# Down's sixteen products dealt as 3, 3, 3, 3, 4 over five slots, and GpSimd's masking products moved to the head of their slot

### Which function is being tuned?

```python
q, k, v = rope(x @ Wq.T), rope(x @ Wk.T), x @ Wv.T         # 32 heads, 8 key heads, head size 8
attn = softmax(q @ k.T * 8 ** -0.5) @ v
x = layernorm(x + attn @ Wo.T)
h = silu(x @ w_gate) * (x @ w_up)                          # 1024 hidden
h_sparse = h * mask                                        # 2 of every 4, by magnitude
x = layernorm(x + h_sparse @ w_down)
```

### What does the change do?

The table of where each slot's Down products begin is another, and in GpSimd's loop the masking products of a slot are issued at its head, ahead of the rotations, the split of x and the split of the maxima.

```diff
-DN_AT, DN_FROM = 17, (0, 2, 5, 8, 12, 16)
+DN_AT, DN_FROM = 17, (0, 3, 6, 9, 12, 16)
 DN_ORDER = [(t, n) for n in range(8) for t in range(2)]
...
                 for slot in range(SLOTS):
+
+                    for unit, at in units(step, slot):
+                        if at in SPARSE_AT:
+                            sparsify(unit, SPARSE_AT.index(at))
                     if bA.real and not first:
                         if slot == ROPE_AT[0]:
                             pool.wait_ge(mb_read, mb_count(step, "qkv3"))
...
                         if at in WINS_AT:
                             count_wins(pool, nc.gpsimd, unit, WINS_AT.index(at))
-                        if at in SPARSE_AT:
-                            sparsify(unit, SPARSE_AT.index(at))
```

### What did one profiled run look like?

One profiled execution on the slowest core, in us unless ns is written; L12 is line 12 of the kernel. 1 busy time (PEld: TensorE's weight loads), 2 busy tenths in 40 slices (PEclk: granted clock), 3 DMA queues, 4 the chain that ended last, 5 costly groups with the idle time before them and its releaser, 6 DMA issues.

```text
span 1087.0 us, 19812 instructions
## 1 busy us (share of the span) xinstructions
PE 1035.9 (95%) x7252; PEld 578.1 (53%) x7252; DVE 908.5 (84%) x1831; ACT 710.1 (65%) x1031; POOL 496.2 (46%) x733
## 2 busy tenths in 40 slices
PE   7998999999999999999999999999999999999997
PEld 6754445454555545454555545455554545455467
DVE  3787779899898989889898989989898988989267
ACT  2046667676677767676777766777676767676652
POOL 5513101846157451865237451765239261523325
PEclk8999999999999999999999999999999999999999
DMA  5401400041001400032001500023000410000000
GB/s 202 53 2 39 67 2 12 21 73 24 21 6 37 75 2 22 21 56 41 3 20 31 79 8 23 22 36 60 1 22 2 78 18 22 2 2 21 2 21 21
DMA packets 22385, 34.54 MB, mean 32 GB/s; under 512 B 3600, under 2 KB 12944, under 8 KB 21904
## 3 DMA queue, kind: packets, MB, share of 16 engines
q1 hardware_dynamic: 21904, 32.75, 15.2%
q10 hardware_dynamic: 384, 0.52, 0.2%
HBM read 12.29 MB, written 4.19 MB: 15 GB/s over the span
## 4 chain that ended last, share of the span: by engine, by line
PE 73%; ACT 19%; issue 4%; DVE 1%; POOL 1%; DMA 1%; SPq 0%; ACTq 0%; POOLq 0%; DVEq 0%
PE ps_s L611 21%; ACT prob L883 17%; PE ps_o L627 10%; PE ma L731 9%; PE ma L719 6%; PE ma L720 5%; PE ma L721 4%; PE mb L673 3%; PE ma L705 3%; PE ma L583 2%; PE ps_m L597 2%; PE mb L688 1%; PE mb L694 1%; PE mb L650 1%; PE mb L643 1%
## 5 line engine op out<-in xcount | busy, mean ns | idle before, releaser
L1044 DVE TENSOR_REDUCE row_max<-ps_m 128x1 f32<-128x512 f32 x1024 | 661.3, 683 | 111.3 <-PE ps_m L597 109.0
L883 ACT ACTIVATE prob<-ps_s 128x1024 f32<-128x1024 f32 x512 | 525.0, 1025 | 272.4 <-PE ps_s L611 261.3
L611 PE MATMUL ps_s<-q_stack,k_stack 26*128 26x512 f32 x1024 | 265.7, 494 | 34.5 <-ACT prob L883 24.8
L627 PE MATMUL ps_o<-prob,v_aug 128*32 128x512 f32 x2048 | 272.8, 605 | 0.0
L611 PEld LDWEIGHTS ps_s<-q_stack,k_stack 26*128 26x128 f32 x1024 | 104.4, 181 | 314.6 <-ACT prob L883 249.6
L597 PE MATMUL ps_m<-k_stack,q_stack 24*128 24x512 f32 x1024 | 257.0, 494 | 0.3
L719 PE MATMUL ma<-feat_rest,wgu_sb 128*128 128x256 f32 x472 | 144.8, 307 | 0.0
L720 PE MATMUL ma<-feat_high,wgu_sb 128*128 128x256 f32 x472 | 132.4, 281 | 0.0
L721 PE MATMUL ma<-feat_high,wgu_sb 128*128 128x256 f32 x472 | 132.1, 280 | 0.0
L731 PE MATMUL ma<-wd_sb,hid 128*128 128x256 f32 x448 | 115.4, 395 | 0.0
L719 PEld LDWEIGHTS ma<-feat_rest,wgu_sb 128*128 128x128 f32 x472 | 88.6, 188 | 29.1 <-DVE hid L1088 16.4
(11 more groups left out here) (184 smaller groups left out, 1217.8 us busy)
## 6 DMA issues: line engine op xcount, KB each, us to landing
q_stack<-feat_hi SPq DMA_DIRECT2D x124, 64.0 KB
xT_sb<-in_xT SPq DMA_DIRECT2D x8, 512.0 KB, 3.6
xr<-in_x SPq DMA_DIRECT2D x16, 256.0 KB, 2.9
q_stack<-feat_lo SPq DMA_DIRECT2D x62, 64.0 KB
out<-xr SPq DMA_DIRECT2D x15, 256.0 KB, 2.2
k_stack<-feat_hi SPq DMA_DIRECT2D x64, 32.0 KB
prob<-in_wg SPq DMA_DIRECT2D x1, 1024.0 KB, 6.2
prob<-in_wu SPq DMA_DIRECT2D x1, 1024.0 KB, 8.2
```

Of the source, the lines that this page charges most:

```text
L611: mm = nc.tensor.matmul(ps_s[:, n % 2, :], k_stack[b.parity][rows, g // GROUPS, kt * P:(kt + 1) * P], q_stack[b.parity][rows, place:place ...
L627: mm = nc.tensor.matmul(ps_o[32 * at:32 * at + 32, :], v_aug[b.parity][:, kt, g, :], prob[:, (4 * quad + i) % 8, :], start=(quad % 8 == 0) ...
L883: nc.scalar.activation(prob[:, at:at + 2, :], ps_s[:, :, :], ACT.Exp, scale=SCALE).then_inc(exp_done, 1)
L1044: nc.vector.tensor_reduce(row_max[:, q % 2, qt % 2, g, place % 4:place % 4 + 1], ps_m[:, max_bank(b, n), :], AX.X, ALU.max).then_inc(maxed, 1)
```

### How fast was the old version?

| what | value |
|---|---|
| median of 3 runs | 1087.85 us (1087.51 to 1088.48) |
| the profiled execution | 1088.81 us, span 1087.0 us |
| TensorE (PE) matmul busy | 1035.9 us, 95% |
| VectorE (DVE) busy | 908.5 us, 84% |
| ScalarE (ACT) busy | 710.1 us, 65% |
| GpSimd (POOL) busy | 496.2 us, 46% |
| chain that ended last | PE 73%, ACT 19%, issue 4%, DVE 1%, POOL 1% |
| PE's longest wait, in total | scores L611 for the exponential L883: 24.8 us, 114 times |
| granted TensorE clock, mean | 0.994 |

### What happened to the run time?

About level: a run takes 0.18% less time than it did.

The changed kernel took 1086.33 us as the median of 22 runs, beside 1087.84 us for the kernel before in as many. The ratio of the two is 0.9982, with a 95% interval of 0.9974 to 0.9989: 1.2 to 2.8 us less, 2.0 us in the middle, while the medians are 1.5 us apart. One run of the changed kernel, 1111.52 us at a granted clock of 0.967, was in a slower state and is left out of the ratio. That is the forecast direction at a half to three quarters of the forecast 2.75 us (1087.85 to 1085.1), and inside the range of 1084.0 to 1087.2 us. The likelier case of the forecast, faster by over 0.2% (0.57), did not come: the ratio is 0.18% faster, which is the case given 0.36, and its interval reaches across that border.

The account below looks back on a forecast made before the run. The prediction took TensorE, busy 95% of the span, as the bound. Per unit 0.43 us shed less 0.22 us cost left 0.21 us, times 14 units 2.9 us: 1085.1 us forecast, range 1084.0 to 1087.2 us.

Parts of the forecast that it names:

- The likelier case of the forecast: Whole kernel: faster by over 0.2%, given a chance of 0.57.
- the case given 0.36: Whole kernel: time within 0.2% of the kernel before, chance 0.36.
- TensorE would wait for hidden tile 4: Slot 7: third product needs the tile near 580.4 us; GpSimd's old order starts the masking products only at 581.34.
- The two ways to a worse time: GpSimd held by late masks, 1090.5 us, or ScalarE taking back 0.43 us, 1087 us; slower had chance 0.07 overall.
- The late masks that were to hold GpSimd: In-order GpSimd waits for masks and holds TensorE and the rotation; 0.4 us a unit would give 1090.5 us.
- ScalarE was to take back the 0.43 us: Slots 7 to 9: ScalarE, which also copies and scales there, takes back the 0.43 us, leaving 1087 us.
- the sum: Each unit: 0.43 us shed less 0.22 us cost, net 0.21 us, times 14 units: 2.9 us.
- this rival: The milder way to a worse time: ScalarE takes back 0.43 us in slots 7 to 9, leaving 1087 us.
- The rotation moves by about 2.6 us: GpSimd, after the masking products: rotation about 2.6 us later, its transpose only at 589.96, queue ending at the same time.

### Why was the prediction right, and where its size was off?

- **Main cause of the measured outcome.** A half slot is the stretch from one pair of score tiles on TensorE to the next. Each sequence's feed-forward work is done in two units, with Down in slots 5 to 9 for the first and 21 to 25 for the second. A half with two Down products was too short to cover ScalarE's exponential (1.02 us and the hand-overs around it), so a third product of 0.43 us cost it only 0.22 us (1.71 to 1.93 us). The half that went from four products to three shed the whole 0.43 us (2.36 to 1.92 us, and 2.48 to 2.05). That is 0.21 us in each unit, as the forecast had it, in all 14 units. In the first units of the sequences nearly all of it was lost again to a wait two slots later. With only the second units changed, the loop over the sequences was 1.31 us shorter, 0.19 us a unit.
- **The masking products must come first on GpSimd.** The prediction said that without the second edit TensorE would wait for hidden tile 4, the first that the second group of masking products makes. With the new table of Down products and GpSimd's old order the kernel took 1094.42 us, and slot 7's first half grew from 1.93 to 3.45 us in six steps. It also said that with the edit nothing would wait there, as the masks are ready when GpSimd reaches them: in the changed kernel the products started at 575.65 us, 0.09 us behind the last mask and with no wait, and slot 7 kept its 1.93 us. With the new order on GpSimd and the old table the kernel took 1087.97 us, the same as before.
- **The two ways to a worse time.** Neither came. The late masks that were to hold GpSimd (1090.5 us) were in time. ScalarE was to take back the 0.43 us through its copies in slots 7 to 9 (1087 us): slot 8 shed all of it, and slots 7 and 9 kept their lengths. The measured 1086.33 us lies nearer to that 1087 than to the 1085.1 us of the forecast, so the time alone would have spoken for it; the half slots rule it out. That the time fell inside the range is in part luck: the loss that did occur was in no term of the sum, and the range was wide enough for this rival. Nor was the rival's price worked out: 0.43 us in seven units would be 3.0 us, the whole gain. The sum's 2.9 us taken from 1087.85 give 1084.95, not quite the 1085.1 us that was forecast.
- **The step that failed: "The rotation moves by about 2.6 us, but ... GpSimd's queue ends at the same time", from which 0.21 us net was taken for all 14 units.** The next thing that TensorE takes from that queue is feat_rest, the remainder of the features when their rounded part is taken off; Gate's first product, the start of the next unit's feed-forward work, reads it in slot 10. Counted from the scores that open slot 10, and as medians of six steps, it used to be done at 0.14 us and its reader started at 0.44 us; with 0.10 us for the hand-over, 0.20 us were to spare. The change moved feat_rest to 0.54 us, about 0.4 us later, and three things have a part in that. TensorE reaches slot 10 earlier by 0.22 us (0.44 gained in slot 8, less 0.22 lost in slot 5). GpSimd's work in slot 6 starts 0.07 us later, as it waits for statistics that VectorE makes from slot 5 on. And the queue did not end at the same time: from slot 6 to the end of feat_rest it takes 14.23 us in the new order and took 14.11 us in the old, 0.12 us more, which shows in the kernel with the new order alone as well. So 0.4 us less the 0.20 us to spare made slot 10's first half 0.20 us longer, 2.04 to 2.24 us, in five steps and 0.15 us longer in a sixth. A first unit gave 0.43 less 0.22 less 0.19, about 0.03 us, in six of seven. The forecast 2.9 us became 1.75 us in the loop.
- **What shows it.** With nothing but two of GpSimd's copies, those that build v (the attention's values), moved behind feat_rest, feat_rest was done at 0.07 us, slot 10 went back to 2.04 us, and the kernel took 1084.84 us, beside 1086.33 with the copies ahead. The loop was then 3.13 us shorter than before; 0.28 us of this is from a half of the first step in which no Down product runs and which differs from trace to trace, and the other 2.85 us are close to the forecast 2.9. With the first units left as they were, the kernel took 1086.53 us: their rebalancing had been worth next to nothing.
- **In whose order.** From the end of its wait in slot 6 to feat_rest GpSimd's list has one idle stretch over 0.1 us (0.17 us, ahead of the offset that is made from the statistics), and its instructions start in program order in all these traces, so work put ahead of feat_rest delays it. The Trainium skill, page "Perfetto Trace Analysis", section "Tensor Engine Instruction (MATMUL, LD_WEIGHTS)", says the same of ScalarE, VectorE and GpSimd: they are strict queues. These traces agree for GpSimd. The prediction had applied this to the rotations and not followed the queue to its next reader. Why the new order makes the queue 0.12 us longer was not tried.
- **The profiled execution flattered the change.** Its span fell by 3.2 us, which looks like the forecast 2.9. But 1.41 us of that lie ahead of the first scores, where the two programs are alike. The ratio of the runs (1.2 to 2.8 us less) and the loop (1.75 us) agree with each other.

### What carries over to other kernels?

When work is evened out on the busiest engine, it reaches later hand-overs earlier. List all that it takes from each in-order helper engine until that engine's next idle gap, with the time that each has to spare, and compare that with all that moves the two together, on both engines: here 0.20 us to spare stood against 0.22 us by which TensorE came earlier and 0.19 us by which the helper came later. A hand-over with little to spare and no wait shows in no list of waits; it is found by comparing the producer's end with the consumer's start, less what the hand-over itself takes. And to size a change of some tenths of a per cent, compare the distance between two fixed instructions inside the loop, not the span.

### What was not expected of the hardware?

The stretch ahead of the first scores differs by up to 1.4 us between executions of programs that are alike there. The first scores started at 63.71 us in the kernel before, at 62.30 us in the changed kernel, and at 62.37, 62.59, 63.23 and 62.84 us in four variants of it (the table alone, GpSimd's order alone, the copies of v moved, the second units alone). The mean granted clock from 20 to 40 us was 0.83, 0.93, 0.88, 0.90, 0.88 and 0.85 in the same order; each mean mixes 2.4 GHz with some microseconds at 1.2 GHz. The slowest start has the lowest clock and the fastest the highest, but 0.88 stands beside both 62.37 and 63.23 us, so the clock is not all of it, and what the rest is was not tried.
